# One unit of mixing per step instead of two in half of the steps, with the convolution 16 steps later

**Profiler page.** One profiled execution on the slowest core, in us unless ns is written; L12 is line 12 of the kernel. 1 busy time (PEld: TensorE's weight loads), 2 busy tenths in 40 slices (PEclk: granted clock), 3 DMA queues, 4 the chain that ended last, 5 costly groups with the idle time before them and its releaser, 6 DMA issues.

```text
span 1908.6 us, 25162 instructions
## 1 busy us (share of the span) xinstructions
PE 1707.1 (89%) x8352; PEld 864.8 (45%) x8352; DVE 1371.7 (72%) x2024; ACT 1297.4 (68%) x1768; POOL 1362.5 (71%) x1062
## 2 busy tenths in 40 slices
PE   2798998978886799999998989999999989999998
PEld 0344444444443455455554545555555533334443
DVE  6577777898888888788889888788889653334111
ACT  0488888877767788776778788677678862224442
POOL 0477777777776999877778899777779973325553
PEclk8899999999998899999999999999999999999999
DMA  3122222377752245667743336677622368864332
GB/s 101 33 78 97 87 92 90 113 249 262 264 198 98 86 133 188 239 243 257 250 149 107 106 120 230 227 254 262 236 94 95 112 214 302 304 213 128 120 123 83
DMA packets 225487, 316.56 MB, mean 166 GB/s; under 512 B 17776, under 2 KB 159312, under 8 KB 225360
## 3 DMA queue, kind: packets, MB, share of 16 engines
q1 hardware_dynamic: 225360, 314.96, 48.5%
HBM read 179.77 MB, written 134.74 MB: 165 GB/s over the span
## 4 chain that ended last, share of the span: by engine, by line
PE 55%; DVE 17%; POOL 12%; ACT 8%; issue 8%; DMA 0%; SPq 0%; ACTq 0%; DVEq 0%
PE psum L923 25%; PE psum L868 12%; PE psum L879 8%; PE psum L902 7%; ACT L457 2%; DVE pol L694 2%; DVE trf L675 2%; ACT Z L432 2%; POOL sq L348 2%; POOL pol L351 2%; DVE Z L669 2%; POOL sq L355 2%; POOL conv_in L339 2%; DVE bst L621 2%; POOL sq L343 1%
## 5 line engine op out<-in xcount | busy, mean ns | idle before, releaser
L923 PE MATMUL psum<-conv_in,convw 128*128 128x512 f16 x2880 | 648.8, 381 | 31.3 <-DVE outs L717 29.4
L923 PEld LDWEIGHTS psum<-conv_in,convw 128*128 128x128 f16 x2880 | 277.5, 97 | 396.2 <-issue 39.7
L879 PE MATMUL psum<-Grow,split 128*128 128x512 f16 x1536 | 367.8, 391 | 23.8 <-DVE Z L669 23.2
L868 PE MATMUL psum<-arena,mixw 128*128 128x512 f32 x512 | 251.3, 614 | 40.3 <-issue 40.2
L902 PE MATMUL psum<-Gcol,Z 128*128 128x254 f16 (+1 forms) x2208 | 279.2, 274 | 6.0 <-issue 5.9
L476 ACT ACTIVATE outs<-psum,gn 128x512 f32<-128x512 f32 x128 | 99.7, 779 | 256.5 <-PE psum L923 233.2
L446 ACT ACTIVATE sq<-trf 128x512 f32<-128x512 f32 x256 | 147.1, 622 | 176.4 <-DVE trf L682 118.3
L339 POOL TENSOR_TENSOR conv_in<-x1t,conv_in 128x1560 f16<-128x1560 f32 x64 | 204.3, 3192 | 83.3 <-ACT conv_in L470 83.3
L686 DVE RECIPROCAL rec<-rec 128x256 f32<-128x256 f32 x128 | 222.7, 1739 | 44.3 <-POOL rec L357 44.2
L669 DVE TENSOR_TENSOR Z<-psum,Z 128x1024 f16<-128x1024 f32 x128 | 155.6, 1216 | 130.1 <-ACT Z L432 130.1
L348 POOL TENSOR_TENSOR sq<-rec,sq 128x512 f32<-128x512 f32 x128 | 195.2, 1525 | 74.7 <-DVE rec L686 74.7
(11 more groups left out here) (157 smaller groups left out, 2423.6 us busy)
## 6 DMA issues: line engine op xcount, KB each, us to landing
pol_dram<-pol SPq DMA_DIRECT2D x128, 512.0 KB, 2.9
arena<-pol_dram SPq DMA_DIRECT2D x128, 512.0 KB, 5.1
x1t<-x_dram SPq DMA_DIRECT2D x64, 640.0 KB, 4.9
raw<-x SPq DMA_DIRECT2D x64, 512.0 KB, 4.3
arena<-x SPq DMA_DIRECT2D x128, 256.0 KB, 5.2
x_dram<-arena SPq DMA_DIRECT2D x256, 128.0 KB, 2.7
out<-outs SPq DMA_DIRECT2D x256, 128.0 KB, 2.1
Zmid<-Z SPq DMA_DIRECT2D x184, 2.0 KB
```

The lines of the kernel that those rows point to most:

```text
L868: ins = T.matmul(psum[:, 4, :], mixw[:, t, :], polin[:, s, :, t, :], start=t == 0, stop=t == 1)
L879: ins = T.matmul(psum[:, f, :], split[:, k, xt, f, c, kb, :], Grow[:, gt, kb].rearrange("p i r -> p (i r)"), start=(kb, xt, gt) == terms[0 ...
L923: ins = T.matmul(psum[:, 5 + n, :], convw[:, b % 2, wt, (0, 2, 1)[n], kx, :], conv_in[:, k % 2, xt, blocks, 4 - kx:4 - kx + W], start=(kx, ...
```

**Old kernel.**

| | before |
|---|---|
| time, median of 3 | 1913.42 us (1912.45 to 1913.62) |
| profiled execution, its own time | 1910.51 us |
| its span | 1908.6 us |
| TensorE busy | 1707.1 us (89%) |
| VectorE / ScalarE / GpSimd busy | 1371.7 (72%) / 1297.4 (68%) / 1362.5 us (71%) |
| granted TensorE clock, mean | 0.971 |

**Task.**

```python
x = x + frft_layer(_gn(x))   # per channel: fractional Fourier transform over both axes,
                             # Y -> concat(abs(Y), angle(Y)/PI) -> 1x1 mixing w (32 x 64)
x = x + conv_layer(_gn(x))   # 5x5 circular convolution on the reflect-padded image, 32 -> 32

def _gn(v, G=16, eps=1e-5):  # statistics over (C/16, H, W) of each of the 4 images
    g = v.reshape(B_, G, C_ // G, H_, W_)
    m, s = jnp.mean(g, axis=(2, 3, 4), keepdims=True), jnp.var(g, axis=(2, 3, 4), keepdims=True)
    return ((g - m) / jnp.sqrt(s + eps)).reshape(v.shape)
```

**Modification.** Each step from `MIX` on now mixes one unit, for 128 steps in a row, where before 16 of every 32 steps mixed two. The statistics of an image, and with them the whole convolution, come 16 steps later, and so does the end of the program: the convolution runs from step 76 to 203. `factor2`, which reads a sum out of the bank that mixing also uses, stands near the start of its step. Each unit's store is issued in its own step.

```diff
--- before.py
+++ after.py
@@ -57,7 +57,7 @@
 
 
     MIX = C + 6
-    STAT2 = MIX + NU // 2
+    STAT2 = MIX + NU
     CONV = STAT2 + 6
     FIRST, LAST = -10, CONV + 2 * B * NCHUNK + 1
 
@@ -140,8 +140,7 @@
             return s if r == 0 and 0 <= s < NGROUP else None
 
         def units_at(n):
-            b, r = divmod(n - MIX, C)
-            return [NU * b + 2 * r + e for e in range(2)] if 0 <= b < B and r < NU // 2 else []
+            return [n - MIX] if 0 <= n - MIX < B * NU else []
 
         def chunk_at(n, ago):
             k, r = divmod(n - CONV + ago, 2)
@@ -271,8 +270,6 @@
                 sp.dma_start(convw_raw[:, 0:2], conv_w).then_inc(S["w_in"], 16)
 
             for n in range(FIRST, LAST + 2):
-                if units_at(n - 1):
-                    store_x1(units_at(n - 1)[1])
                 if chunk_at(n, 4) is not None:
                     load_chunk(chunk_at(n, 4))
                 for u in units_at(n + 2):
@@ -790,6 +787,8 @@
                     mean2(stat2_at(n, 1))
                 if stat2_at(n, 2) is not None:
                     var2(stat2_at(n, 2))
+                if stat2_at(n, 4) is not None:
+                    factor2(stat2_at(n, 4))
                 if channel(n - 3):
                     reciprocal(n - 3)
                 if stat2_at(n, 3) is not None:
@@ -812,12 +811,9 @@
                     channel_stats(n + 10)
                 if channel(n - 1):
                     (full_rows if wide(n - 1) else butterflies)(n - 1)
-                if units:
-                    add_mixed(units[1])
                 if group_at(n, -7) is not None:
                     spread1(group_at(n, -7))
                 if stat2_at(n, 4) is not None:
-                    factor2(stat2_at(n, 4))
                     weights(stat2_at(n, 4))
 
         @block.tensor
@@ -940,8 +936,6 @@
                     mix(units[0])
                 if channel(n - 1):
                     second(n - 1)
-                if units:
-                    mix(units[1])
                 for j in range(2):
                     if chunk_at(n, -j) is not None:
                         conv_part(chunk_at(n, -j), j)
```

**Estimate beforehand.** TensorE's work, 1707 us, was taken as only moved, so the change is worth its effect on TensorE's 201 us of idle time. 33 + 8 - 23 = 18 us less gave 1895 us, range 1874 to 1924 us.

**Effect.** Change in run time: +0.23%.

| | before | after |
|---|---|---|
| time, median of 20 runs each | 1913.06 us (1910.68 to 1916.74) | 1917.43 us (1910.68 to 1926.12) |
| ratio after / before | | 1.0023, 95% interval 1.0015 to 1.0032 |
| profiled execution / its span | 1910.51 / 1908.6 us | 1921.95 / 1920.0 us |
| TensorE busy | 1707.1 us | 1713.1 us |
| granted TensorE clock, mean | 0.971 | 0.963 |

The changed kernel is slower by 0.23%, 4.4 us in the medians; 18 us less had been forecast. The two profiled spans differ by more, by 11.4 us: the executions of the kernel after spread over 15 us, and the profiled one lies above their median. So differences of a few us between stages of two profiles can be chance.

What follows compares the result with a forecast made beforehand.

Steps and rivals of the forecast that it cites:

- Beside the convolution: Steps 60 to 133: gaps of some 60 us fall to 25 to 30 with one unit per step, 33 us back.
- At the end: Last mixing, after the channels: 16.5 of 155 us idle; at half the rate of units, 8 us back.
- Steps without convolution: Steps 38 to 75: 83 us of idle TensorE against about 60 us in steps 38 to 59 before, costing 23 us.
- step estimate: Steps 38 to 75: 10.9 us with two units becomes about 9.5 us with one, 2.2 us of it idle TensorE.
- The way to the other side: One-unit steps without convolution keep 10.4 us, adding 34 us; even convolution steps idle 0.5 us more; about 1925 us; slower 0.26.
- Its other half: The even steps beside the convolution still idle 0.5 us more than the forecast took.

**Why the prediction was wrong.**

**The main cause of the measured outcome.** The change puts 16 steps of convolution behind the last channel, where only TensorE works, and so the end takes 72.4 us longer. All that lies ahead of the end gives back 61.0 us (profiled spans: 1908.6 us before, 1920.0 after); it would have had to be more than 72. With the delay alone, still two units in half of the steps, the end took 82.0 us longer, 49.5 us came back, and the kernel took 1946.7 us. The shortfall lies in the steps that now have no convolution. With one unit of mixing they take 10.9 us, as much as the steps with two did (176.9 / 16 = 11.1 us in steps 38 to 53 before), while steps with no unit take 9.7 us. Against the delay alone, spreading the units evenly costs 15.6 us in steps 38 to 69 and gains 37.2 us elsewhere. With product and addition of the one unit moved to where the second unit's had stood, those steps took 10.3 us and the whole kernel 1899.6 us, 18 us less than the changed kernel and 12 us less than the kernel before: it is the place of the unit in the engines' order of work that turned a gain into a loss.

**TensorE's idle time, term by term.** The forecast was that TensorE's work is only moved, so that the change is worth what it does to the idle time.
- Beside the convolution 33 us of gaps were to come back. Right: the idle time there fell from 47 us (steps 60 to 126 before) to 12 us (steps 76 to 126 after). With one unit in every step TensorE is without a gap (194.00 of 194 us).
- At the end, with mixing at half the rate, 8 us. It was 14 us, from 24.6 to 10.4.
- Steps without convolution were to idle 23 us more than before (83 against 60). This is the step that failed: its 9.5 us per one-unit step measured 10.9 us in steps 38 to 69, and in all these steps TensorE idles 106 us against 51, which is 55 us more. 81 of the 106 lie in steps 38 to 69, the other 25 in steps 70 to 75, where each engine waits for the chain of statistics (13.0 us per step), and for which the forecast took no more than for a plain step.
- TensorE's work was to stay 1707 us. It became 1713 us, with the granted clock at 0.82 to 0.91 in the steps without convolution.

35 + 14 - 55 - 6 = -12, the 11.4 us by which the spans differ, but for rounding.

**Why the step estimate failed.** The forecast took a two-unit step without convolution (10.9 us, VectorE busy 9.6), subtracted one unit and got 9.5 us. It measured 10.9. Three things, with what shows each:
- The two units of a step had different prices. The first stands before the butterflies (two VectorE operations that combine the results of the second pass, and for which ScalarE waits), in a loop between VectorE and ScalarE; the second stood behind them, where VectorE had time. The change keeps the dear place and drops the cheap one. In steps 38 to 53, dropping the second unit brought 11.1 down to 10.8 us; in steps 54 to 69, taking the first away as well (as the delay alone does) brought 10.9 down to 9.7 us. Moving product and addition to the second unit's place brought 10.3 us and 1899.6 us in all.
- Without the second unit the folding (additions and subtractions on VectorE that prepare a channel pair) runs beside a GpSimd instruction and takes 3.1 and 4.6 us in turn instead of 2.4. With 43 us of useless VectorE work put back in that place the same 32 steps took only 3.8 us longer: about 24 us of it filled idle time of VectorE, and the folding became 12.7 us shorter. How much of the 10.9 us the longer folding causes is not shown. Steps without any unit took 9.7 us with folding as long, and with only the addition moved late the first 16 steps still took 10.4 us with short folding.
- The forecast mixed two accounts, and two errors partly cancelled. Its 38 steps of 9.5 us make 361 us, where 426 us were measured: 65 us more, all of it idle time if the work is as booked. But it booked 7.3 us of busy TensorE per step, where 8.4 were measured, 42 us in all. 83 + 65 - 42 is the 106 us of idle time measured. That the 83 us were not further off is luck.

**The way to the other side** had been told as steps without convolution that keep 10.4 us by chains and a lower clock, plus 0.5 us more of idle time in each step beside the convolution, at about 1925 us. Its own terms add up to more: 1895 + 34 is 1929 us, and 0.5 us in each of 51 steps makes it 1954. The measured median lies near the 1925 us by chance. The chains were it, and more so (10.9 us); the clock was not. With filler matmuls, useless products that keep TensorE busier, the clock rose from 0.91 to 0.98 and the 32 steps stayed (347.5 and 348.5 us). Its other half, gaps that remain beside the convolution, did not happen.

**What to carry to other kernels.**

In a pipeline where each engine runs its list in order, an instruction is priced by its place: ask whether it stands inside the loop that sets the step or in its engine's idle part, and do not take a mean price off a stage. A delay moves the work of the last stage out from under the others at its full length (82 us here when nothing else changed), and it pays only as far as the steps that it leaves shrink by as much; check for these what paces them once the moved work is gone. When an engine's work shrinks or moves, look at what its next instructions will now run beside, the smallest ones too, if another engine waits for them.

**What the runs showed of the hardware.**

A VectorE copy of 128x8 float32 took 0.11 us beside an idle GpSimd and up to 1.17 us when it started during a GpSimd `tensor_tensor`, and a `tensor_tensor` with both inputs in on-chip memory 1.82 instead of 0.67 us. A `tensor_tensor` of 128x2 took 0.16 us, and 3.06 us when it started within the 3.14 us of a GpSimd `tensor_tensor`; with a product waiting for it, TensorE idled 2.2 us each time. So a small instruction can take ten to twenty times its length, by when it starts. TensorE at a granted clock of 0.91 instead of 0.98 cost nothing in steps 38 to 69 (348.5 and 347.5 us), where TensorE did not set the pace.
